# Mamba-2 block and 16-expert MoE on 8 cores: expert weights stored with one row per partition

### What is the reference?

```python
x = x + mamba2(layernorm(x))          # in_proj, causal conv, chunked state-space scan, gate, out_proj
h = layernorm(x)                      # 8192 tokens of 2048
scores = sigmoid(h @ router_w.T)      # 16 experts
topk_idx = top_k(scores + e_bias, 4)
w = scores[topk_idx]; w /= w.sum() + 1e-20
for e in range(16):                   # gate_up_proj [16, 1536, 2048], down_proj [16, 2048, 768]
    g, u = split(h @ gate_up_proj[e].T)
    routed += w[:, e] * ((silu(g) * u) @ down_proj[e].T)
shared = (silu(h @ shared_gate_w.T) * (h @ shared_up_w.T)) @ shared_down_w.T
out = x + routed + shared
```

### What was edited?

The host stores the routed experts' weights in three arrays in place of one. In wex each block of 128 rows x 2048 f32 lay by itself, 18 to an expert. Now row 128*e + p holds all that partition p needs of expert e: wga 16384 columns (banks 0 and 1, read by the precast), wgb 8192 (bank 2), wdn 12288 (down). Bank 2 is then one indirect DMA with rows of 32 KB in place of four with rows of 8 KB, down one with rows of 48 KB in place of six with rows of 8 KB, both with the index of banks 0 and 1; the two other index tables and the VectorE operations that fill them go. The bytes are the same.

```diff
--- before.py
+++ after.py
@@ -90,9 +90,9 @@
         gpsimd.dma_start(out=wc[3][:, 2048 * c:2048 * c + 2048],
                          in_=din["wsx"][128 * c:128 * c + 128, :]).then_inc(hand["s_ps"], 16)
         return
-    dst, col = (wc[c // 4], c % 4) if c < 8 else (wc[2], c - 12)
+    dst, col = wc[c // 4], c % 4
     gpsimd.dma_start(out=dst[128 * e:128 * e + 128, 2048 * col:2048 * col + 2048],
-                     in_=din["wex"][(18 * e + c) * 128:(18 * e + c + 1) * 128, :]
+                     in_=din["wga"][128 * e:128 * e + 128, 2048 * c:2048 * c + 2048]
                      ).then_inc(hand["s_pc"], 16)
 
 
@@ -1132,8 +1132,6 @@
         return t
     wrbi = hand["wrb"][:, :, :].rearrange("p k e -> p (k e)").bitcast(I32)
     idxG = wrbi[:, 0:47]
-    idx2 = crt[:, 128:316].bitcast(I32).rearrange("p (t q) -> p t q", q=4)
-    idx3 = small("idx3", [128, 47, 6], I32, 1152)
     idxt = wrbi[:, 48:96]
     idxs = crt[:, 316:364].bitcast(I32)
     idxS = small("idxS", [128, 8], I32, 32)
@@ -1247,7 +1245,6 @@
 
             def pool(gpsimd):
                 r_wc = gpsimd.to_reg(NE * 128 - 1)
-                r_wex = gpsimd.to_reg(NE * 18 * 128 - 1)
                 r_tok = gpsimd.to_reg(TOK - 1)
                 r_out = gpsimd.to_reg(TOK + 127)
 
@@ -1255,28 +1252,21 @@
                     t, P = tile_of(i - 8), place(i)
                     if i >= 9:
                         gpsimd.wait_ge(s_gu, 3 * (i - 2) + j + 1)
-                    if j < 2:
-                        gpsimd.indirect_dma_start(
-                            out=PG[P][:, j, :], out_offset=None, in_=wc[j][:, :],
-                            in_offset=bass.IndirectOffsetOnAxis(ap=idxG[:, t:t + 1], axis=0),
-                            bounds_check=r_wc, oob_is_err=False).then_inc(d_G[P][j], 16)
-                    else:
-                        for q in range(4):
-                            gpsimd.indirect_dma_start(
-                                out=PG[P][:, j, 2048 * q:2048 * q + 2048], out_offset=None,
-                                in_=din["wex"][:, :],
-                                in_offset=bass.IndirectOffsetOnAxis(ap=idx2[:, t, q:q + 1], axis=0),
-                                bounds_check=r_wex, oob_is_err=False).then_inc(d_G[P][j], 16)
+                    src = wc[j] if j < 2 else din["wgb"]
+                    gpsimd.indirect_dma_start(
+                        out=PG[P][:, j, :], out_offset=None, in_=src[:, :],
+                        in_offset=bass.IndirectOffsetOnAxis(ap=idxG[:, t:t + 1], axis=0),
+                        bounds_check=r_wc, oob_is_err=False).then_inc(d_G[P][j], 16)
 
                 def load_down(i):
                     t, P = tile_of(i - 8), place(i)
                     if i >= 9:
                         gpsimd.wait_ge(s_dn, 4 * (i - 1))
-                    for kc in range(6):
-                        gpsimd.indirect_dma_start(
-                            out=PD[P][:, kc, :], out_offset=None, in_=din["wex"][:, :],
-                            in_offset=bass.IndirectOffsetOnAxis(ap=idx3[:, t, kc:kc + 1], axis=0),
-                            bounds_check=r_wex, oob_is_err=False).then_inc(d_D[P], 16)
+                    gpsimd.indirect_dma_start(
+                        out=PD[P][:, :, :].rearrange("p k o -> p (k o)"), out_offset=None,
+                        in_=din["wdn"][:, :],
+                        in_offset=bass.IndirectOffsetOnAxis(ap=idxG[:, t:t + 1], axis=0),
+                        bounds_check=r_wc, oob_is_err=False).then_inc(d_D[P], 16)
 
                 def gather(s):
                     if s >= 3:
@@ -1344,10 +1334,8 @@
                         n = nload[i]
                         if i < 8:
                             tensor.wait_ge(hand["d_GS"][j], 16)
-                        elif j < 2:
+                        else:
                             tensor.wait_ge(d_G[P][j], 16 * n)
-                        else:
-                            tensor.wait_ge(d_G[P][j], 64 * n)
                     if i < 8:
                         src = xlT[:, i, :, :]
                     else:
@@ -1409,7 +1397,7 @@
                             if i < 8:
                                 tensor.wait_ge(hand["d_GS"][3], 16)
                             else:
-                                tensor.wait_ge(d_D[P], 96 * nload[i])
+                                tensor.wait_ge(d_D[P], 16 * nload[i])
                             if i == 0:
                                 tensor.wait_ge(s_sig, 1)
                             else:
@@ -1611,19 +1599,9 @@
                     vector.wait_ge(s_v.h, m)
                     m = s_v.up(vector.scalar_tensor_tensor(
                         t16[:, 0:47, 0], tef[:, 0:47], 128.0, same[:, :], op0=ALU.mult, op1=ALU.add))
-                    m = s_v.up(vector.scalar_tensor_tensor(
-                        t16[:, 0:47, 1], tef[:, 0:47], float(18 * 128), same[:, :],
-                        op0=ALU.mult, op1=ALU.add))
-                    vector.wait_ge(s_v.h, m)
-                    m = s_v.up(vector.tensor_scalar(idxG[:, :], t16[:, 0:47, 0], chrow[:, 0:1], None,
-                                                    op0=ALU.add))
-                    vector.wait_ge(s_v.h, m)
-                    vector.tensor_tensor(
-                        idx3[:, :, :], t16[:, 0:47, 1].unsqueeze(2).to_broadcast([128, 47, 6]),
-                        _bc(chrow[:, 12:18], 1, 47), op=ALU.add)
-                    vector.tensor_tensor(
-                        idx2[:, :, :], t16[:, 0:47, 1].unsqueeze(2).to_broadcast([128, 47, 4]),
-                        _bc(chrow[:, 8:12], 1, 47), op=ALU.add).then_inc(s_idw, 1)
+                    vector.wait_ge(s_v.h, m)
+                    vector.tensor_scalar(idxG[:, :], t16[:, 0:47, 0], chrow[:, 0:1], None,
+                                         op0=ALU.add).then_inc(s_idw, 1)
 
                     m = s_v.up(vector.scalar_tensor_tensor(
                         pos[:, :, :], _bc(cex[:, :], 1, 8), 128.0, prk[:, :, :],
@@ -1742,7 +1720,8 @@
         ("convw", [128, NCC * 4]), ("convb", [128, NCC]),
         ("dtb", [NH, 1]), ("alog", [NH, 1]), ("dpp", [128, 32]),
         ("normw", [128, 32]), ("w2t", [DIN, D]), ("wrt", [D, NE]),
-        ("ebias", [1, NE]), ("wex", [NE * 18 * 128, D]), ("wsx", [18 * 128, D]),
+        ("ebias", [1, NE]), ("wga", [NE * 128, 16384]),
+        ("wgb", [NE * 128, 8192]), ("wdn", [NE * 128, 12288]), ("wsx", [18 * 128, D]),
     ]:
         din[name] = nc.dram_tensor(name, shp, F32, kind="ExternalInput").ap()
 
@@ -1830,10 +1809,10 @@
     sh["ebias"] = C(A(L0_ffn_e_bias).reshape(1, NE))
     gu = A(L0_ffn_gate_up_proj).reshape(NE, 2, 3, 256, 4, 4, 128)
     dn = A(L0_ffn_down_proj).transpose(0, 2, 1).reshape(NE, 6, 128, D)
-    wex = np.empty((NE, 18, 128, D), np.float32)
-    wex[:, 0:12] = gu.transpose(0, 2, 4, 6, 5, 1, 3).reshape(NE, 12, 128, D)
-    wex[:, 12:18] = dn
-    sh["wex"] = wex.reshape(NE * 18 * 128, D)
+    wg = gu.transpose(0, 2, 4, 6, 5, 1, 3).reshape(NE, 12, 128, D).transpose(0, 2, 1, 3)
+    sh["wga"] = C(wg[:, :, 0:8]).reshape(NE * 128, 16384)
+    sh["wgb"] = C(wg[:, :, 8:12]).reshape(NE * 128, 8192)
+    sh["wdn"] = C(dn.transpose(0, 2, 1, 3)).reshape(NE * 128, 12288)
     sg = np.stack([A(L0_ffn_shared_gate_w), A(L0_ffn_shared_up_w)]).reshape(2, 3, 256, 4, 4, 128)
     wsx = np.empty((18, 128, D), np.float32)
     wsx[0:12] = sg.transpose(1, 3, 5, 4, 0, 2).reshape(12, 128, D)
```

### What did one profiled run look like?

One profiled execution on the slowest core, in us unless ns is written; L12 is line 12 of the kernel. 1 busy time (PEld: TensorE's weight loads), 2 busy tenths in 40 slices (PEclk: granted clock), 3 DMA queues, 4 the chain that ended last, 5 costly groups with the idle time before them and its releaser, 6 DMA issues.

```text
span 2949.8 us, 35964 instructions; the slowest of 8 cores (2812.7 to 2949.8 us)
## 1 busy us (share of the span) xinstructions
PE 2220.8 (75%) x11962; PEld 1037.2 (35%) x11962; DVE 1065.6 (36%) x1995; ACT 975.5 (33%) x1612; POOL 898.6 (30%) x933
## 2 busy tenths in 40 slices
PE   3778888888888884899589775766657665777776
PEld 1334434344343442344334332332323232333332
DVE  4576666767667664123253111111111111111111
ACT  3656576666666664000201111111111111111111
POOL 0111121211212111010022554545445453555552
PEclk9889999999999996899789887987878787888888
DMA  7799978788787877678676989396979797856827
GB/s 196 146 121 133 128 108 115 109 113 116 108 115 108 116 99 153 119 124 193 236 157 136 227 189 212 58 240 110 227 117 218 142 221 134 178 135 125 157 46 176
DMA packets 167746, 432.24 MB, mean 147 GB/s; under 512 B 69056, under 2 KB 85824, under 8 KB 152576
## 3 DMA queue, kind: packets, MB, share of 16 engines
q0 software_dynamic: 145280, 363.65, 71.6%
q1 hardware_dynamic: 22288, 66.30, 7.3%
HBM read 1016.36 MB, written 156.31 MB: 398 GB/s over the span
## 4 chain that ended last, share of the span: by engine, by line
PE 28%; another core or an unknown queue 12%; DMA 12%; issue 3%; DVE 3%; POOL 2%; ACT 0%; DVEq 0%; ACTq 0%; POOLq 0%; SPq 0%
PE pgu L1358 12%; PE pm L1051 7%; PE pd L1421 7%; DMA PG<-wex,g_rt 5%; DMA PD<-wex,idx 4%; DMA PG<-wc,g_wrb 2%; DMA xl_scr<-xn 1%; POOL PD L1276 1%; PE ptf L1383 1%; PE ph L1369 1%; DVE hm L1512 1%; DMA ynb<-yn_scr 1%; DVE hTm L1519 0%; POOL PG L1265 0%
## 5 line engine op out<-in xcount | busy, mean ns | idle before, releaser
L429 PE MATMUL pq<-xln,wt 128*128 128x512 bf16 x3184 | 732.9, 382 | 18.4 <-ACT sz L622 16.3
L1421 PE MATMUL pd<-PD,hTm 128*128 128x512 bf16 x1320 | 396.8, 460 | 259.2 <-DVE hTm L1519 104.2
L1358 PE MATMUL pgu<-PG,xTm 128*128 128x512 bf16 x2256 | 549.4, 393 | 39.8 <-DMA PG<-wex,g_rt 36.9
L429 PEld LDWEIGHTS pq<-xln,wt 128*128 128x128 bf16 x3184 | 302.7, 99 | 378.4 <-issue 53.4
L1519 DVE COPY hTm<-ph 128x256 bf16<-128x256 bf16 x165 | 48.0, 291 | 833.4 <-PE ph L1369 405.8
L1358 PEld LDWEIGHTS pgu<-PG,xTm 128*128 128x128 bf16 x2256 | 220.5, 101 | 288.3 <-issue 85.1
L381 POOL TENSOR_TENSOR accq<-accq,g 128x1024 f32<-128x1024 f32 x32 | 75.1, 2346 | 808.2 <-ACT g L686 808.2
L1276 POOL DMA_INDIRECT PD<-wex,idx x282 | 281.1, 997 | 85.9 <-issue 79.2
L1421 PEld LDWEIGHTS pd<-PD,hTm 128*128 128x128 bf16 x1320 | 140.7, 112 | 457.3 <-issue 374.5
L808 DVE SCALAR_TENSOR_TENSOR acc<-raw,cw,acc 128x1024 f32<-128x1024 bf16 x192 | 246.5, 1284 | 122.3 <-ACT acc L638 108.5
L1478 ACT ACTIVATE xTm<-ptf 128x512 bf16<-128x512 bf16 x188 | 112.0, 596 | 351.4 <-remote 174.5
(11 more groups left out here) (220 smaller groups left out, 2464.2 us busy)
## 6 DMA issues: line engine op xcount, KB each, us to landing
wc<-wex POOLq DMA_DIRECT2D x128, 512.0 KB, 22.9
wt<-w1p POOLq DMA_DIRECT2D x66, 512.0 KB, 19.8
xf<-xin SPq DMA_DIRECT2D x16, 1024.0 KB, 5.6
wc<-wsx POOLq DMA_DIRECT2D x18, 512.0 KB, 48.9
yn_scr<-gw SPq DMA_DIRECT2D x32, 256.0 KB, 2.3
ynb<-yn_scr SPq DMA_DIRECT2D x4, 2048.0 KB, 23.1
g_xln2f<-w2t POOLq DMA_DIRECT2D x8, 1024.0 KB, 25.9
xres<-xin SPq DMA_DIRECT2D x32, 256.0 KB, 5.5
```

What stands on the lines that cost most here:

```text
L429: mm = tensor.matmul(pq[q % 2][0:m, 0:b - a], w[:, kc, 0:m], xln[:, kc, a:b], start=(kc == 0), stop=(kc == KC - 1))
L1358: mm = tensor.matmul(pgu[(3 * i + j) % 2][:, :], src[:, kc, :], PG[P][:, j, 512 * kc:512 * kc + 512], start=(kc == 0), stop=(kc == KC - 1))
L1421: mm = tensor.matmul(pd[db // 2][:, (db % 2) * 512:(db % 2) * 512 + 512], hT[i % 2][:, kc, :], PD[P][:, kc, db * 512:db * 512 + 512], star ...
```

### What were the times without the change?

| | |
|---|---|
| time, median of 3 runs | 2974.02 us (2958.74 to 2983.83) |
| profiled execution: time, span of the slowest core | 2952.46 us, 2949.8 us |
| span of the cores | 2812.7 to 2949.8 us |
| PE / PEld busy | 2220.8 us (75%) / 1037.2 us (35%) |
| DVE / ACT / POOL busy | 1065.6 (36%) / 975.5 (33%) / 898.6 us (30%) |
| PD<-wex (L1276), PG<-wex (L1265) on POOL | 282 x 997 ns, 188 x 989 ns |
| DMA queue q0 (GpSimd's) | 145280 packets, 363.65 MB, 71.6% of 16 engines |
| mean granted TensorE clock, core 4 | 0.897 |

### Did it help?

The kernel now needs 4.3% less time.

The changed kernel takes 0.9572 of the time of the kernel before, 95% interval 0.9497 to 0.9646: some 127 us of 2979 us less (medians of all executions: 2892.71 us after, 2978.93 before). The profiled execution took 2850.52 us, with a span of 2847.9 us on core 0, now the slowest. Executions in which one half of the chip had a lower clock are left out of the ratio; the medians hold them.

What follows compares the result with a forecast made beforehand. GpSimd's indirect DMAs were taken to bound routed tiles that keep their expert, full DMA engines those that load one. 2974 less 150 plus 30 us given back made about 2850 us, range 2760 to 2950.

Steps and rivals of the forecast that it cites:

- GpSimd's train of issues: Tiles that keep their expert: thirteen indirect DMAs, 1.3 us each, set the 27.5 us rhythm; eight go, 10.4 us.
- TensorE's floor: Tiles that keep their expert: TensorE becomes the limit at 20 to 22 us, freeing 4 to 5 us in some 30 tiles.
- What is given back: Tiles that load an expert: part of the quiet tiles' win returns as longer waits for loads, 30 us.
- Nothing gained in the load: Tiles that load an expert: DMA engines are full for 48 us, the bytes stay, so no gain is counted there.
- The small packets: Loading tiles: small packets, 46586 of 75249, fall by about two thirds, estimated at 2 to 3 us a tile.
- The way to the other side: Expert loads: 32 or 48 KB descriptors move slower, 25% on about 17 loads adds 190 us, about 3040 us; slower: 0.08.
- VectorE's wait: Before the last block's hTm copy: cause not named by the trace; goes with the GpSimd train in most tiles, not all.

### Why was the prediction right, and which of its terms were off?

The forecast was 2850 us, some 124 us less than before; the gain measured is 0.9572 (0.9497 to 0.9646), some 127 us. That fewer issues on GpSimd shorten the tiles that keep their expert, and that part of it is given back at the loads, was right. But the gain of each such tile and the part given back were put too low and the number of tiles too high. These errors cancelled, so that the sum came so close is in part luck.

**Main cause: eight issues fewer on GpSimd, not the longer rows.** With eight indirect DMAs that move nothing put back into each tile, and the long rows kept, the kernel took 1.0018 (0.9972 to 1.0064) of the time before, so the whole gain is gone. The prediction said that GpSimd's train of issues (the thirteen indirect DMAs behind each scatter) paces the tiles that keep their expert. As a length of time this held on cores 0 to 3 only. On core 4, where it was read, the train with its scatter takes 18.8 of the 27.5 us.

**What a quiet tile becomes (one that keeps its expert, with no load beside it).** The prediction took 20 to 22 us as TensorE's floor and a gain of 4 to 5 us in some 30 tiles, 120 to 150 us. The two don't fit: 27.5 less 20 to 22 is 5.5 to 7.5 us. The step that failed is the floor: it is 16.8 us, with TensorE busy all through at full clock. The price of a matmul, 0.22 us, was right (0.215), but transposes and handovers, for which some 4 to 6 us were left, take 1.25 us. On core 4, the slowest before, 20 quiet intervals went from 25.6 to 16.8 us each, 176 us in all. The count was too high, the gain of each too low.

**What is given back.** It was put at 30 us; on core 4 the other 26 intervals grew from 777.7 to 837.8 us, 60 us. TensorE's wait for the down weights there went from 75.9 to 300.1 us. Most of that took the place of other waits, as these tiles grew by 60 us only. Faster quiet tiles reach the next expert load sooner, and the load takes as long as ever. So 176 less 60 is 116 us net on this core.

**Nothing gained in the load.** Right: with every tile loading its expert, the old layout took 4015.5 us and the new one 4008.4 us (one execution of each), with full DMA engines and 211 and 212 GB/s.

**The small packets.** The prediction put their fall at two thirds (it was 58%), gave it 2 to 3 us of DMA time a tile, and did not add it to the sum. Rightly: with the eight skipped DMAs put back, 16 rows in each in place of 128 are 42112 small packets fewer on a core, and took 2978 us against 2973 us.

**The way to the other side**, that rows of 32 and 48 KB move at a lower rate, did not come: that too is shown by the 4015.5 against 4008.4 us.

**What the prediction did not see.** It read one core, and took its 27.5 us for the rhythm of all. The kernel before had two kinds of core. On cores 0 to 3 a quiet tile took 18.0 to 18.8 us, which is just GpSimd's train (on core 0: 1.9 us and 13 times 1.3 us are 18.8 us). On cores 4 to 7 it took 23.9 to 25.6 us: there VectorE, ScalarE and GpSimd also waited for signals of TensorE, up to 12.8 us at a time, after TensorE had gone on. TensorE in turn stood idle for up to 7.7 us, and behind such a wait it ran at a granted clock of 0.50, eight matmuls in 3.57 us in place of 1.89. These cores also set the time: the slowest before was core 4, which won 116 us in its routed tiles, while core 0, the slowest in the profile after, won 48.5 us. With GpSimd kept busy for as long by arithmetic in place of the eight DMAs, the tiles took 18.5 to 19.1 us on all cores and the kernel 0.9764 (0.9702 to 0.9827). So a little under half of the gain is the train's length, which any work on GpSimd would cost, and a little over half the late signals, which came almost only with the many indirect DMAs; the intervals leave the shares uncertain by a third to a half. The prediction had noticed that the trace didn't name the cause of VectorE's wait, and came near the time without it, because the wait goes when the train does.

Why indirect DMAs make TensorE's signals late on one half of the chip is open; no run here tells it, nor whether it is their issue on GpSimd or their completions that count. That it is not VectorE held up on its own account can only be argued: ScalarE's and GpSimd's waits for TensorE were late in the same tiles, and cores 0 to 3 ran the same program without it.

### What carries over to other kernels?

A skipped indirect DMA is not free: it takes GpSimd 1.3 us from one issue to the next (1.2 us with 16 rows in place of 128), whether its rows move or not, so count the issues per tile, compare their sum with TensorE's work per tile, and merge them until the train fits. Longer rows were not worth a new layout for their own sake: 8 KB rows loaded at the rate of 32 and 48 KB rows. Before sizing a term from one core's timeline, look at the same stretch on a core of the other half of the chip, and when a stage has both quiet and loading tiles, expect part of what the quiet ones win to return as longer waits for the loads (60 of 176 us on core 4 here, nothing on core 0, where only 41 us were won).

### What did the hardware show that was not expected?

With 14 indirect DMAs in a tile, late signals of TensorE made a quiet tile 5 to 7 us longer on four cores of the chip than on the other four: on cores 4 to 7 in the profile before, on cores 0 to 3 on another chip. The granted clock was the same (0.896 to 0.904 on cores 4 to 7 before, 0.896 to 0.908 on cores 0 to 3). With 9 in a tile it was 1 to 3 us, with 6 nothing. Eight of the 14 with 16 rows in place of 128 left it as it was (one execution), and arithmetic of the same length on GpSimd brought hardly any (11.1 us on one core, 4.1 us on another, in the whole stage).
